# Mixture-of-experts tail: the second product of each expert tile made in column halves of 128 instead of whole rows of 256

## The chip, the cores and the metric

The program runs on one core of one Trainium2 chip. A core has five engines that run side by side, each with its own list of instructions: TensorE (PE) multiplies matrices, VectorE (DVE) and ScalarE (ACT) work element by element, GpSimd (POOL) does odd work and issues some transfers, SyncE (SP) issues most transfers. They meet only at semaphores. A matrix product on TensorE is a pair of instructions: LDWEIGHTS puts a 128x128 operand into the array (rows marked PEld in the profile), MATMUL streams the other operand's columns past it (rows marked PE). The metric is the device time of one execution in microseconds. The kernel before took 1499.8 us (median of two runs, 1498.71 and 1500.89).

## The reference

For 64 sequences of 64 tokens with 256 features, four layers follow one another: a conditional two- or three-product network per sequence, an adapter with one of 16 experts per sequence, a 16-head attention block with feed-forward, and a top-2 mixture of 8 experts. Only the last one bears on the change:

```python
combine = jnp.zeros((N, E), h_flat.dtype).at[jnp.arange(N)[:, None], idx].add(gates)
hid = jax.nn.relu(jnp.einsum('nd,edf->nef', h_flat, exp_w1) + exp_b1)
eout = jnp.einsum('nef,efd->ned', hid, exp_w2) + exp_b2
y = jnp.einsum('ned,ne->nd', eout, combine)
return x + y.reshape(x.shape)
```

Here N = 4096 tokens, E = 8 experts, d = 256 features and f = 1024 hidden units; each token goes to its two best experts.

## The kernel before, in words

The program has three stages. The first one (to about 250 us) does the conditional network, the second one (to about 976 us) the adapter, the attention and the feed-forward network in eight groups of eight sequences, with router and ranking at its end. The third stage, the tail (from about 1000 us), is the mixture of experts, and the change lies in it alone.

Ahead of the tail, every token's row has been scattered twice to `rows_in`, sorted by expert. The tail goes over 71 tiles (`MT`) of 128 rows, each of one expert, with a buffer number `k` that alternates between 0 and 1. For tile t:

- SP loads 1 MB of first weights into `w1slot[k]` and 128 rows into `xs[k]`.
- `lay` on PE transposes the rows (2 matmuls, L1076); DVE copies them to `xsT`.
- `up` on PE makes the first product in plain float32: 8 chunks of hidden units by 2 halves of the features, 16 products of 128 columns (L1088). Each float32 product is two LDWEIGHTS and MATMUL pairs in the trace. ACT adds the bias and applies relu into `hid` (L1135).
- DVE splits `hid` into `hid_h` and `hid_l` (L2013, L2017), a rounded high part and the rest, both of type fp32r, TensorE's reduced float32. The second weights of all experts were split ahead of the tail in the same manner into `w2high` and `w2low`.
- `down` on PE makes the second product out of these parts: for each of the FC = 8 chunks f of hidden units the three terms high by high, high by low and low by high. The 128x128 piece of `hid` is the operand that is loaded, and the weights of one chunk, 128 by 256, are streamed (L1101). An fp32r product is one LDWEIGHTS and MATMUL pair. All 24 accumulate into the 256 columns of one PSUM bank, `bank8(6 + k)`.
- DVE adds the second bias and multiplies by the gate (L2027, L2030), and POOL adds the 128 rows to `sums` by an indirect transfer (L2205). Two transfers of `sums` on SP and two on ACT give the output at the end.

On PE the order is written out: `up(t+1)`, `lay(t+2)`, `down(t)`, and the same again for the next tile. `down(t)` waits for the two parts of the split of tile t (`hid_parted`) and for DVE having read the PSUM bank two tiles back (`y_copied`). The DVE order per tile is `turn(t+2)` (the copy to `xsT`), `part_hid(t+1)`, `take(t)`.

Of the kernel before, what the change touches and what calls it, by code (L numbers as in the profile page):

```python
# [32 lines left out]
B, S, D = 64, 64, 256  # L33
P = 128
DC = D // P
# [6 lines left out]
FC = FF // P  # L42
# [137 lines left out]
def part(i, n, at=0, size=None):  # L180

    size = n if size is None else size
    if isinstance(i, int):
        return slice(i * n + at, i * n + at + size)
    return bass.ds(i * n + at, size)
# [11 lines left out]
def build(nc, t):  # L197

    ctx = ExitStack()
    with ctx:  # L200
        def sb(name, shape, dt=F32, of=ctx):
            return of.enter_context(nc.sbuf_tensor(name, shape, dt))
# [3 lines left out]
        def sem(name):  # L206
            if name not in sems:
                sems[name] = ctx.enter_context(nc.semaphore(name))
            return sems[name]
# [178 lines left out]
        w2low, w2high = (sb(n, [P, NE * FC, D], F32R) for n in ("w2low", "w2high"))  # L388
# [4 lines left out]
        hid_h, hid_l = (sb(n, [P, 2, FC, P], F32R) for n in ("hid_h", "hid_l"))  # L393
# [269 lines left out]
        def _(pe):  # L663
            mm = nc.tensor.matmul
# [35 lines left out]
            ck = lambda c: slice(c * P, (c + 1) * P)  # L700
# [350 lines left out]
            for c in range(DC):  # L1051
                for k in range(2):
                    last = mm(PS[:, c:c + 1], wo[:, k, ck(c)], col("L2_cond_bv", k), start=(k == 0), stop=(k == 1))
# [16 lines left out]
            bank8 = lambda k: (PA if k < 4 else PB)[:, k % 4, :]  # L1070
# [21 lines left out]
            def down(t_, k, first=False):  # L1092

                e = pe.value_load(meta[0:1, 0, part(t_, 1)], min_val=0, max_val=NE - 1)
                if not first:
                    pe.wait_ge(sem("y_copied"), t_ - 1)
                for f in range(FC):
                    if f % 4 == 0:
                        pe.wait_ge(sem("hid_parted"), 2 * t_ + (f // 4 + 1))
                    for n, (h, w) in enumerate(((hid_h, w2high), (hid_h, w2low), (hid_l, w2high))):  # L1100
                        last = mm(bank8(6 + k)[:, 0:D], h[:, k, f, :],  # L1101
                                  w[:, bass.ds(e * FC + f, 1), :].rearrange("p a n -> p (a n)"),
                                  start=(f + n == 0), stop=(f == FC - 1 and n == 2))
                last.then_inc(sem("y_filled"), 1)

            pe.wait_ge(*ub.read(NG + 1, "rk"))
# [7 lines left out]
            for t_ in range(2):  # L1114
                if t_:
                    up(t_ + 1, 1 - t_)
                lay(t_ + 2, t_)
                down(t_, t_, True)
            with pe.Fori(1, (MT - 3) // 2) as j:
                for k in range(2):  # L1120
                    up(2 * j + (k + 1), 1 - k)
                    lay(2 * j + (k + 2), k)
                    down(2 * j + k, k)
            for t_ in range(MT - 3, MT):
                if t_ + 1 < MT:
                    up(t_ + 1, (t_ + 1) % 2)
                if t_ + 2 < MT:
                    lay(t_ + 2, t_ % 2)
                down(t_, t_ % 2)
# [1113 lines left out]
```

## Time and profile before

| what | us |
|---|---|
| median of the runs | 1499.8 |
| profiled execution | 1501.2 |
| its span | 1499.2 |
| outside the span | 2.0 |
| PE busy (MATMUL) | 1244.4 (83%) |
| DVE busy | 848.1 (57%) |
| ACT busy | 625.9 (42%) |
| POOL busy | 544.6 (36%) |
| DMA moved | 159.57 MB |

The profile is of one execution. "Busy" of PE counts each MATMUL from its start to its modelled end, and consecutive ones overlap, so the distance from one start to the next (the pitch below) says more of what a matmul costs than its duration does. The granted clock (PEclk) is a share of TensorE's full 2.4 GHz; the lower level is 0.50.

### The profile page before, as it was taken

The page shows a single profiled execution, that of the slowest core. Times are in us where ns is not written, and L with a number is a line of the kernel's source. Part 1 is how long each engine was busy: PE and PEld are TensorE (multiplying, and loading weights), DVE is VectorE, ACT ScalarE, POOL GpSimd, SP SyncE. Part 2 cuts the span into 40 slices and gives each one's busy share as a digit, 9 for nine tenths or more (in the row PEclk, how much of TensorE's full clock was granted, in tenths as well). Part 3 has the DMA queues.
Part 4 walks back from the last instruction along what each step waited for, and adds up shares of the span by engine and source line. Part 5 has one row for each costly group of instructions (what it writes and reads, how often), then busy time and mean ns, then how long its engine had stood idle before and what let it go on. Part 6 is the DMA issues. An engine that isn't in the chain of part 4 may idle for free.

```text
span 1499.2 us, 33339 instructions
## 1 busy us (share of the span) xinstructions
PE 1244.4 (83%) x9974; PEld 1048.7 (70%) x9975; DVE 848.1 (57%) x2150; ACT 625.9 (42%) x1338; POOL 544.6 (36%) x636
## 2 busy tenths in 40 slices
PE   3598783385989898989899897539999999999993
PEld 3587773153657575756565665339999999999993
DVE  6577774335456858585848574644445444444451
ACT  3355551132747373737364545413333333333331
POOL 4478682213132242434334223332323333233232
PEclk9799996578999999999999998759999999999997
DMA  7311115022223232323204108166666666666664
GB/s 167 92 45 50 42 47 82 27 42 29 43 30 57 29 86 29 85 28 69 43 29 69 43 1 267 59 161 210 183 205 199 187 208 191 194 207 185 203 202 131
DMA packets 152217, 159.57 MB, mean 106 GB/s; under 512 B 81248, under 2 KB 130904, under 8 KB 151960
## 3 DMA queue, kind: packets, MB, share of 16 engines
q1 hardware_dynamic: 132584, 132.56, 32.4%
q0 software_dynamic: 13616, 17.78, 5.8%
q10 hardware_dynamic: 5952, 8.40, 2.0%
q8 instruction: 36, 0.59, 0.2%
q14 instruction: 29, 0.24, 0.1%
HBM read 130.97 MB, written 31.92 MB: 109 GB/s over the span
## 4 chain that ended last, share of the span: by engine, by line
PE 61%; DVE 12%; issue 4%; POOL 3%; ACT 3%; DMA 1%; SPq 1%; POOLq 0%; DVEq 0%; ACTq 0%
PE banks_b L1101 13%; PE banks_a L671 11%; PE banks_a L1088 9%; PE banks_b L1088 8%; PE banks_a L847 4%; PE banks_a L754 3%; PE banks_b L671 2%; PE banks_b L792 2%; PE banks_b L779 1%; PE banks_b L863 1%; DVE more L1590 1%; ACT early L1135 1%; PE banks_a L1076 1%; PE banks_b L771 1%; DVE sc L1519 1%
## 5 line engine op out<-in xcount | busy, mean ns | idle before, releaser
L1101 PE MATMUL banks_b<-w2high,hid_h 128*128 x568 | 166.5, 293 | 0.0
L1101 PE MATMUL banks_b<-w2high,hid_l 128*128 x568 | 160.7, 283 | 0.0
L1101 PE MATMUL banks_b<-w2low,hid_h 128*128 x568 | 160.6, 283 | 0.0
L1135 ACT ACTIVATE hid<-banks_a,b1c 128x128 f32<-128x128 f32 x288 | 82.2, 368 | 181.6 <-PE banks_a L1088 181.6
L1135 ACT ACTIVATE hid<-banks_b,b1c 128x128 f32<-128x128 f32 x280 | 79.9, 369 | 150.1 <-PE banks_b L1088 150.1
L2205 POOL DMA_INDIRECT sums<-ys,idxc x71 | 118.8, 1673 | 55.9 <-POOL idxc L2202 51.2
L1088 PE MATMUL banks_a<-xsT,w1slot 128*128 128x128 f32 x1152 | 136.4, 278 | 0.0
L1088 PEld LDWEIGHTS banks_a<-xsT,w1slot 128*128 128x128 f32 x1152 | 133.8, 195 | 0.0
L1088 PE MATMUL banks_b<-xsT,w1slot 128*128 128x128 f32 x1120 | 130.8, 275 | 0.0
L1088 PEld LDWEIGHTS banks_b<-xsT,w1slot 128*128 128x128 f32 x1120 | 128.2, 192 | 0.0
L847 PE MATMUL banks_a<-late,wff 128*128 128x512 f32 x256 | 123.7, 642 | 1.5 <-ACT early L1135 1.5
L2202 POOL CAST idxc<-sc 128x1 uint32 (+1 forms) x71 | 14.5, 205 | 268.3 <-DMA sums<-ys,idxc 246.1
L2003 DVE COPY xsT<-banks_a 128x256 f32<-128x256 f32 x71 | 30.1, 424 | 143.5 <-PE banks_a L1076 143.5
L1101 PEld LDWEIGHTS banks_b<-w2low,hid_h 128*128 128x128 f32 x568 | 108.6, 191 | 0.0
L1101 PEld LDWEIGHTS banks_b<-w2high,hid_h 128*128 128x128 f32 x568 | 108.5, 191 | 0.0
L1101 PEld LDWEIGHTS banks_b<-w2high,hid_l 128*128 128x128 f32 x568 | 108.5, 191 | 0.0
L2102 POOL TENSOR_TENSOR sc<-sc,smx 128x1024 f32<-128x1024 f32 x32 | 60.2, 1901 | 131.8 <-DVE smx L1525 131.8
L847 PEld LDWEIGHTS banks_a<-late,wff 128*128 128x128 f32 x256 | 52.0, 208 | 63.4 <-issue 60.8
L2017 DVE TENSOR_TENSOR hid_l<-hid,hid_h 128x512 fp32r<-128x512 f32 x142 | 91.4, 684 | 0.0
L2027 DVE TENSOR_TENSOR ys<-banks_b,b2rows 128x256 f32<-128x256 f32 x71 | 30.1, 425 | 82.4 <-PE banks_b L1101 42.5
L1135 ACT ACTIVATE late<-banks_a,colv 128x512 f32<-128x512 f32 x80 | 54.2, 706 | 52.2 <-PE banks_a L671 50.6
L1558 DVE TENSOR_TENSOR dlow<-late,dhigh 128x512 fp32r<-128x512 f32 x16 | 11.1, 692 | 111.7 <-ACT dhigh L1135 111.7
(383 smaller groups left out, 3033.7 us busy)
## 6 DMA issues: line engine op xcount, KB each, us to landing
w1slot<-L_cond_exp_w SPq DMA_DIRECT2D x71, 1024.0 KB, 5.0
early<-fside_Bx16xSxS SPq DMA_DIRECT2D x64, 256.0 KB, 5.4
xs<-rows_in SPq DMA_DIRECT2D x71, 129.0 KB, 4.4
w2raw<-L_cond_exp_w SPq DMA_DIRECT2D x8, 1024.0 KB, 13.2
r_ins<-x SPq DMA_DIRECT2D x72, 64.0 KB, 2.1
early<-x1n SPq DMA_DIRECT2D x8, 512.0 KB, 4.0
sums<-xres SPq DMA_DIRECT2D x8, 512.0 KB, 5.9
x1n<-xmT ACTq DMA_DIRECT2D x36, 64.0 KB, 2.0
```

Source lines behind the costliest of these rows:

```text
L671: last = mm(o, a, b, start=(k == 0), stop=(k == len(pairs) - 1))
L754: last = mm(o, xmT[:, k, b * S:(b + 2) * S], wv[:, k, :], start=(k == 0), stop=(k == 1))
L792: last = nc.tensor.transpose(ub.bank(f"pt{duo}{k}")[:, m * P:(m + 1) * P], sc[:, n // 8, 2 * (n % 8):2 * (n % 8) + 2, :].rearrange("p a b ...
L847: last = mm(ua.bank(f"g{c}"), wf2[:, k, ck(c)], fT[:, k, :], start=(k == 0), stop=(k == FC - 1))
L1088: last = mm(bank8(2 + 2 * k + h)[:, ck(f % 4)], w1slot[k][:, c, ck(f)], xsT[:, k, ck(c)], start=(c == 0), stop=(c == 1))
L1101: last = mm(bank8(6 + k)[:, 0:D], h[:, k, f, :], w[:, bass.ds(e * FC + f, 1), :].rearrange("p a n -> p (a n)"), start=(f + n == 0), stop=( ...
L1135: return nc.scalar.activation(out, src, func, **kw)
L2003: cp(xsT[:, k, :], bank8(k)[:, 0:D]).then_inc(sem("xsT_copied"), 1)
L2017: tt(hid_l[:, k, at, :], hid[:, k, at, :], hid_h[:, k, at, :].bitcast(F32), ALU.subtract)\
L2027: after(tt(ys[:, k, :], bank8(6 + k)[:, 0:D], b2rows[:, bass.ds(e, 1), :].rearrange("p a n -> p (a n)"), ALU.add), "y_biased", t_ + 1)
L2102: g.tensor_tensor(sc[:, pr, :, :], sc[:, pr, :, :], wide, ALU.subtract)\
L2205: g.indirect_dma_start(out=sums, out_offset=bass.IndirectOffsetOnAxis(ap=idxc[:, k:k + 1], axis=0), in_=ys[:, k, :], in_offset=None, compu ...
```

## The change

Only `down` on PE is edited. A loop over the DC = 2 column halves is put around the loop over the chunks. Each pass makes the 24 products for 128 columns of the output, `ck(c)` being columns 128c to 128c + 127. The wait for the split stays in the first pass; the signal `y_filled` still comes behind the last product.

```diff
-                for f in range(FC):
-                    if f % 4 == 0:
-                        pe.wait_ge(sem("hid_parted"), 2 * t_ + (f // 4 + 1))
-                    for n, (h, w) in enumerate(((hid_h, w2high), (hid_h, w2low), (hid_l, w2high))):
-                        last = mm(bank8(6 + k)[:, 0:D], h[:, k, f, :],
-                                  w[:, bass.ds(e * FC + f, 1), :].rearrange("p a n -> p (a n)"),
-                                  start=(f + n == 0), stop=(f == FC - 1 and n == 2))
+                for c in range(DC):
+                    for f in range(FC):
+                        if c == 0 and f % 4 == 0:
+                            pe.wait_ge(sem("hid_parted"), 2 * t_ + (f // 4 + 1))
+                        for n, (h, w) in enumerate(((hid_h, w2high), (hid_h, w2low), (hid_l, w2high))):
+                            last = mm(bank8(6 + k)[:, ck(c)], h[:, k, f, :],
+                                      w[:, bass.ds(e * FC + f, 1), ck(c)].rearrange("p a n -> p (a n)"),
+                                      start=(f + n == 0), stop=(f == FC - 1 and n == 2))
                 last.then_inc(sem("y_filled"), 1)
```

On PE, in the first `down` of the tail, the list of before begins as follows (TENSOR_LOAD and the ISA rows fetch the tile's expert number, ISA and REGISTER_ALU ahead of a matmul work out the address of its weights; 128x256 is the output):

```order
L1094 TENSOR_LOAD sc
L1094 ISA x2
L1101 ISA
L1101 MATMUL banks_b<-w2high,hid_h 128x256
L1101 REGISTER_ALU
L1101 MATMUL banks_b<-w2low,hid_h 128x256
L1101 MATMUL banks_b<-w2high,hid_l 128x256
```

The last five rows stand there eight times, once per chunk. In the changed kernel the same place reads:

```order
L1102 ISA
L1102 MATMUL banks_b<-w2high,hid_h 128x128
L1102 REGISTER_ALU
L1102 MATMUL banks_b<-w2low,hid_h 128x128
L1102 MATMUL banks_b<-w2high,hid_l 128x128
```

These five rows stand there sixteen times, eight for each half: 48 matmuls in place of 24, and 16 pairs of address instructions in place of 8. The line number moves from 1101 to 1102. No instruction of DVE, ACT, POOL or SP is added, taken away or moved. The matmuls are paired with weight loads one to one as before, so there are 48 LDWEIGHTS in place of 24 too.

## Rows read from the trace of the kernel before

**Rows 1.** The page, parts 1 and 2: busy time; 40 slices of the span in tenths.
```profile
span 1499.2 us, 33339 instructions
PE 1244.4 (83%) x9974; PEld 1048.7 (70%) x9975; DVE 848.1 (57%) x2150; ACT 625.9 (42%) x1338; POOL 544.6 (36%) x636
...
PEclk9799996578999999999999998759999999999997
```

**Rows 2.** Windows: stretch, its length, busy us (instructions) per engine, clock, DMA.
```profile
1010.00:1476.00 466.00, 465.87 (x4056) 465.67 (x4054) 226.72 (x558) 158.70 (x557) 145.98 (x208) 1.00 0.65 194
1476.00:1500.00 24.00, 0.00 (x0) 0.00 (x0) 0.78 (x2) 0.00 (x0) 2.39 (x3) 0.58 0.62 186
```

**Rows 3.** The chain that ended last, 1200 to 1215 us: start, us, what.
```profile
1200.15 3.57 PE banks_a L1088 x32
1203.72 0.22 PE banks_a L1076 x2
1203.94 2.87 PE banks_b L1101 x24
1206.81 3.57 PE banks_b L1088 x32
1210.38 0.22 PE banks_a L1076 x2
1210.60 2.87 PE banks_b L1101 x24
```

**Rows 4.** Line L1101: ns min/median/max, first and last start in us, shape.
```profile
L1101 PEldq FUSED_REGOPS  x568: 55/55/65, 1009.3 to 1474.3; - x190
L1101 PEldq ALU_OP  x568: 32/32/36, 1009.5 to 1474.4; - x190
L1101 PEld LDWEIGHTS banks_b<-w2high,hid_h x568: 187/192/193, 1010.5 to 1475.2; 128*128 128x128 f32 x190
...
L1101 PE MATMUL banks_b<-w2low,hid_h x568: 279/283/284, 1010.8 to 1475.5; 128*128 x190
```

**Rows 5.** Timeline of PE, routing products of 8 columns: start, us, what, count.
```profile
653.72 3.57 PE L863 MATMUL banks_b<-wrt,more 128*128 128x8 f32 x16 [2.75 <-DVE more L1593]
...
886.99 1.85 PE L863 MATMUL banks_b<-wrt,more 128*128 128x8 f32 x16
...
948.30 1.85 PE L863 MATMUL banks_b<-wrt,more 128*128 128x8 f32 x16
```

**Rows 6.** Line L863: weight loads and matmuls of 8 columns, ns min/median/max.
```profile
L863 PEld LDWEIGHTS banks_b<-wrt,more x128: 186/333/339, 496.1 to 973.5; 128*128 128x128 f32 x128
L863 PE MATMUL banks_b<-wrt,more x128: 173/361/383, 496.1 to 973.6; 128*128 128x8 f32 x128
```

**Rows 7.** Timeline of PE: fp32r products of 512 columns.
```profile
684.12 0.62 PE L671 MATMUL banks_a<-thigh,wlow 128*128 128x512 f32 x2
684.57 0.62 PE L671 MATMUL banks_a<-thigh,whigh 128*128 128x512 f32 x2
```

**Rows 8.** Windows: the granted clock (before the last two figures) around sparse work.
```profile
648.00:652.00 4.00, 2.97 (x7) 0.95 (x5) 4.00 (x3) 0.50 (x1) 3.64 (x2) 1.00 1.10 133
652.00:656.00 4.00, 2.28 (x11) 2.28 (x11) 3.66 (x13) 0.00 (x0) 0.18 (x1) 0.72 0.00 0
656.00:660.00 4.00, 4.00 (x11) 2.45 (x11) 3.79 (x7) 0.00 (x0) 0.83 (x1) 0.50 0.00 0
...
887.00:888.00 1.00, 1.00 (x11) 1.00 (x9) 0.80 (x2) 0.00 (x0) 0.00 (x0) 1.00 0.00 0
```

**Rows 9.** Timeline, one tile on the other engines: start, us, engine, what, idle before.
```profile
1205.12 1.75 POOL L2205 DMA_INDIRECT sums<-ys,idxc  x1 [0.78 <-POOL idxc L2202]
...
1205.35 1.28 DVE L2017 TENSOR_TENSOR hid_l<-hid,hid_h 128x512 fp32r<-128x512 f32 x2
...
1210.36 0.37 PE L1101 MATMUL banks_b<-w2high,hid_h 128*128 x1
...
1211.30 0.39 SPq L630 DMA_DIRECT2D w1slot<-L_cond_exp_w  x1
```

**Rows 10.** Who waited for whom, the longest: us in total, times, longest.
```profile
POOL idxc L2202 <- DMA sums<-ys,idxc: 246.1, 66, 4.8
```

## The prediction

> **What bounds the kernel now.** I first read where TensorE stands over the whole span: it is busy 83% of 1499.2 us, and its granted clock is full from two thirds of the span on [rows 1]. The change touches only the tail, so next comes the window over it: in the 466 us from 1010 to 1476 us PE is busy for 465.87, at clock 1.00, while DVE has 227 us, ACT 159 and POOL 146, and the DMA engines are used at 0.65 [rows 2]. The chain of waits says the same: it stays on PE, 3.57 us for the 32 float32 matmuls of the first product, 0.22 us for two transposes, 2.87 us for the 24 fp32r matmuls of the second product, then again from the start [rows 3]. That is a period of 6.66 us per tile, and PE waits for nothing in it. What is added to PE in `down` is added to the time, 71 times.
>
> **The pitch now.** 2.87 us over 24 is 119.6 ns from one fp32r matmul of 256 columns to the next. All are at full speed: the medians are 192 ns for a weight load and 283 ns for a matmul, and the longest load takes 193 [rows 4]. These durations overlap, so they are no prices. 256 columns at 2.4 GHz are 106.7 ns; the rest of the 119.6 is about 13 ns. With 512 columns the pitch is (684.57 - 684.12)/2 = 225 ns [rows 7], of which 213.3 are columns. So today the streamed columns could explain the pitch. The question of the case is what a matmul costs when its columns are halved and its weight load is not.
>
> **What the change adds.** Per tile, 24 pairs of load and matmul with 256 columns become 48 pairs with 128 columns. The number of streamed columns, 6144, stays. The number of loads of a 128x128 operand doubles.
>
> The lower bound on a pair comes from the routing products, the rows with the fewest columns: the same 128x128 float32 load, and only 8 columns behind it. At full clock 16 of them take 1.85 us [rows 5], and the last one's own duration is 0.173 [rows 6], so the pitch is (1.85 - 0.17)/15 = 112 ns, while 8 columns are 3 ns. So the load sets a floor of 112 ns. The shortest loads there take 186 ns against 192 in `down` [rows 4, 6]; an fp32r operand is not loaded faster. The float32 matmuls of 128 columns in `up` have a pitch of 3.57/32 = 112 ns too [rows 3]. The upper bound of the expected case is the pitch of today, 119.6 ns: the 8 ns that fp32r has above the float32 pitch stay if they belong to the change of weights, and vanish if they belong to the streaming.
>
> - At 112 ns: 48 x 0.112 = 5.37 us, 2.50 more than 2.87, times 71 is 177 us.
> - At 119.6 ns: 5.74 us, 2.87 more, times 71 is 204 us.
>
> The rows are equally near to either (the one shares the number type, the other the load as the limit), so I take the middle, 116 ns: 48 x 0.116 = 5.55 us, 2.68 more per tile, **+190 us**.
>
> **What else is issued.** The address work doubles: 16 times 55 + 32 ns instead of 8 times [rows 4], 1.39 us per tile on PE's sequencer. It lies beside 5.5 us of matmuls, as 0.70 lies beside 2.87 now, and costs nothing. If the matmul queue ever ran dry, it would cost at most the added 0.70 us per tile, 49 us; the chain shows no such place now. The wait for the split stays in the first pass. The split of a tile ends on DVE at 1205.35 + 1.28 = 1206.63, and its `down` starts at 1210.36 [rows 9]: 3.7 us of slack, which grows, since a longer `down(t)` lies ahead of it. `y_filled` comes later behind the start of `down` by the same 2.7 us; behind it on DVE stand the bias and gate of the tile, then the next copy of `xsT`, which can't be due before the next `up` has passed on PE. POOL waits for its own scatter (246 us in all, up to 4.8 each [rows 10]) with a period of 6.66 us; at 9.3 us it waits longer for DVE, and nobody waits for it. The next first weights are asked for at 1211.30, after `up`, and have a period to land; with 0.65 of DMA used now [rows 2] it becomes about 0.65 x 6.66/9.34 = 0.46. The 24 us after PE's end hold the last scatter and the output and stay as they are [rows 2].
>
> **The sum.** Profiled execution 1501.2 us (span 1499.2 and 2.0 outside), plus 190, is 1691 us. The median of the runs is 1.4 below that execution, so **1690 us** against 1499.8.
>
> **Rivals.**
>
> *The short fp32r matmul runs at float32's price.* No row shows an fp32r matmul below 256 columns. A float32 product of 128 columns takes two pairs, 2 x 112 = 224 ns [rows 3]. If fp32r fell back to that below 256 columns, `down` would take 48 x 0.224 = 10.73 us, 7.86 more, times 71 is 558: **2058 us**. Against it: the built program has one MATMUL per half, encoded as before except for the columns, and the pitches of 256 and 512 columns follow the columns. It can't be excluded. Chance 0.10.
>
> *The clock falls.* For more than half of each tile the array now streams 53 ns out of 116. In this trace the clock fell to 0.72 and 0.50 around the routing products at 653 us, which came after 2.75 us without work; but at 887 us the same products, in a dense stretch, kept 1.00 [rows 5, 8]. If `down` ran at half clock its pitch would be the one seen there, (3.57 - 0.36)/15 = 214 ns: 48 x 0.214 = 10.27, +7.40 x 71 = 525, **2025 us**, and 2350 if `up` fell too (a doubled period of 9.34 us); a clock that falls now and then gives anything between. PE never rests in the tail, so chance 0.05.
>
> *The loads hide: no change.* This is the one that ends on the other side. If the load of an fp32r operand ran wholly beside the previous matmul, whatever its length, the pitch would be half of today's, 59.8 ns, and `down` would take 2.87 us as now: **1500 us**. It decides from a pitch below 68.6 ns on (30 us, 2%, over 71 tiles is 0.42 us; 3.29/48). The 112 ns at 8 columns speak against it, and so does the equal duration of the loads [rows 5, 6]. Chance 0.02.
>
> *The loads hide in part.* Midway between 59.8 and 112, at 86 ns, `down` takes 4.13 us, +1.26 x 71 = 89: **1589 us**. For it speaks only that the 112 ns are of float32 and not of fp32r. Chance 0.02. The Trainium skill has a rule to this effect (TensorE: Matmul & The Clock Gate, section on the back-to-back issue gap): a sustained stream of load and matmul pairs with 128 columns costs about 81 ns per matmul. By it `down` would take an estimated 3.89 us and the kernel an estimated 1572 us. The trace's 112 ns at 8 columns disagree with it for a four-byte operand, so it changes only this rival.
>
> **How the numbers follow.** The expected case has 0.80, the rivals 0.10, 0.05, 0.02 and 0.02, and 0.01 is left for what I don't see. The predicted time is the expected case's, 1690. Its own bounds are 1677 and 1704. The range is 1660 to 1745: down to a load without any overhead (106.7 ns, +160), up to a pitch of 132 ns (+245), which also holds the 49 us of uncovered address work and a clock that falls for a few tiles. It leaves out the two cases near 2050 and the two below 1600. Slower by over 2% (about what a measurement of this kernel can tell from no change) are all but the case of hidden loads: 0.97 slower, 0.02 within 2%, 0.01 faster.
>
> **What would show it.** In the profile after, the chain's piece of 48 second-product matmuls lasts 5.4 to 5.7 us and the period is 9.2 to 9.6 us; the pieces of 3.57 and 0.22 us stay; the tail's window has clock 1.00 and PE without idle time; the weight loads stay at 192 ns, and their pitch is the matmuls' pitch. A piece of 10.7 us at clock 1.00 means the float32 price, a clock below 1.00 the clock rival, a piece near 2.9 hidden loads. The prediction is wrong as a whole if the piece grows and the period doesn't, for then PE was not the bound.

## The result, and the profile after

The changed kernel takes 1672.78 us (median of two runs, 1672.19 and 1673.36) against 1499.8: 1.1163 times the time, 95% interval 1.1127 to 1.12. It is slower by 173 us. The forecast was 1690 (1660 to 1745).

The page's head of the changed kernel: span, busy time and instructions per engine, and the granted clock in 40 slices.

```profile
span 1670.2 us, 37883 instructions
PE 1421.9 (85%) x11678; PEld 1226.1 (73%) x11679; DVE 847.9 (51%) x2150; ACT 625.7 (37%) x1338; POOL 548.8 (33%) x636
...
PEclk9898985789999999999998859999999999999997
```

DVE and ACT are busy for as long as in [rows 1]; PE has 1704 matmuls more, which is 24 x 71. A window inside the tail (stretch, length, PE, PEld, DVE, ACT, POOL, clock, DMA share, GB/s) answers to [rows 2]:

```profile
1006.00:1646.00 640.00, 640.00 (x5737) 640.00 (x5736) 226.17 (x558) 158.60 (x557) 149.94 (x208) 1.00 0.50 141
```

PE never rests in the 640 us, the clock stays at 1.00, and DVE and ACT do the work of before in it. From the first second-product matmul to the last, the tail takes from 1006.6 to 1648.5 us; before it took from 1010.6 to 1475.6, so it grew by 177 us. The chain of waits of the changed kernel, from 1208 us on (start, us, what), answers to [rows 3]:

```profile
1208.16 5.31 PE banks_b L1102 x48
1213.47 3.62 PE banks_a L1088 x32
1217.09 0.22 PE banks_a L1076 x2
1217.31 5.31 PE banks_b L1102 x48
```

The second product took 2.87 us for 24 matmuls and takes 5.31 for 48: 110.6 ns per matmul in place of 119.6. The piece of `up` went from 3.57 to 3.62. The period is 1217.31 - 1208.16 = 9.15 us in place of 6.66, and 2.49 x 71 = 177 us. Inside a `down` the steps are slightly longer than its average: from the second matmul to the last one, in PE's timeline,

```profile
1208.06 0.27 PE L1102 MATMUL banks_b<-w2low,hid_h 128*128 x1
...
1213.20 0.27 PE L1102 MATMUL banks_b<-w2high,hid_l 128*128 x1
```

46 steps take 5.14 us, 112 ns each; so are the 48 + 32 + 2 matmuls of a period on average (9.15/82). The pieces of the chain, 5.31 and 3.62, only put the border between `down` and `up` a little differently. The weight loads did not change in duration, and the matmuls are only 8 ns shorter for half the columns (line L1102, ns min/median/max, to be set beside [rows 4]):

```profile
L1102 PEld LDWEIGHTS banks_b<-w2low,hid_h x1136: 191/192/193, 1006.7 to 1648.3; 128*128 128x128 f32 x190
L1102 PE MATMUL banks_b<-w2low,hid_h x1136: 273/275/278, 1006.7 to 1648.4; 128*128 x190
```

### The profile page after: what moved, and what is told of

It reads as the page before. It is cut to its first block, busy times and chain, and to the rows that moved or that the text cites. A ratio compares the mean times of both kernels' runs of the same rounds, so it can differ in the third digit from the quotient of the medians.

```text
span 1670.2 us, 37883 instructions
## 1 busy us (share of the span) xinstructions
PE 1421.9 (85%) x11678; PEld 1226.1 (73%) x11679; DVE 847.9 (51%) x2150; ACT 625.7 (37%) x1338; POOL 548.8 (33%) x636
## 4 chain that ended last, share of the span: by engine, by line
PE 66%; DVE 10%; issue 4%; POOL 3%; ACT 3%; DMA 1%; SPq 1%; POOLq 0%; DVEq 0%; ACTq 0%
PE banks_b L1102 23%; PE banks_a L671 10%; PE banks_a L1088 8%; PE banks_b L1088 8%; PE banks_a L847 4%; PE banks_a L754 3%; PE banks_b L671 2%; PE banks_b L792 2%; PE banks_b L779 1%; PE banks_b L863 1%; DVE more L1591 1%; ACT early L1136 1%; PE banks_a L1076 1%; PE banks_b L771 1%; DVE sc L1520 1%
## 5 line engine op out<-in xcount | busy, mean ns | idle before, releaser
L1102 PE MATMUL banks_b<-w2high,hid_h 128*128 x1136 | 314.2, 277 | 0.0
L1102 PE MATMUL banks_b<-w2low,hid_h 128*128 x1136 | 312.0, 275 | 0.0
L1102 PE MATMUL banks_b<-w2high,hid_l 128*128 x1136 | 311.9, 275 | 0.0
L1102 PEld LDWEIGHTS banks_b<-w2high,hid_l 128*128 128x128 f32 x1136 | 218.2, 192 | 0.0
L1102 PEld LDWEIGHTS banks_b<-w2low,hid_h 128*128 128x128 f32 x1136 | 218.2, 192 | 0.0
L1102 PEld LDWEIGHTS banks_b<-w2high,hid_h 128*128 128x128 f32 x1136 | 218.0, 192 | 0.0
L2196 POOL COPY b1c<-eb 128x8 f32 x71 | 68.4, 964 | 14.8 <-ACT hid L1136 14.8
```

Source lines behind the costliest of these rows:

```text
L1102: last = mm(bank8(6 + k)[:, ck(c)], h[:, k, f, :], w[:, bass.ds(e * FC + f, 1), ck(c)].rearrange("p a n -> p (a n)"), start=(f + n == 0), ...
L2196: g.tensor_copy(b1c[:, k, :], eb1[:, bass.ds(e * FC, FC)]).then_inc(sem("b1_ready"), 1)
```

## The experiments

The load theory: a pair of weight load and matmul costs at least what the load costs, about 111 ns for a 128-column operand of four bytes. The rivals: the columns are what costs (fp32r streams short rows slowly; called the column theory below), the distance between two matmuls onto the same PSUM columns, a fixed price per matmul, the address instructions.

**The change once more, timed in three rounds** (no edit).

> The changed kernel once more, for a better ratio and for the places outside the tail's 71 periods. In the profile shown after, the period grew from 6.66 to 9.15 us, which is 2.49 x 71 = 177 us, but the time grew by 173. Load theory (every pair of weight load and fp32r matmul costs at least the 111 ns of a 128-column load): 177 us from the tail, so 1671 to 1677. If the missing 4 to 6 us are a real effect of the change outside the periods, the tail's first second-product matmul starts at 1006 to 1007 us again, where the kernel before had 1010.5; if they are scatter between executions, the start varies.

Measured: 1676.16 us, ratio 1.1188 (1.1145 to 1.1231), 176 us more than the 1500.24 of before. The 177 us of the periods explain it. The missing 4 us of the first pair of medians are most likely scatter: the seven runs of the kernel before that were timed here lie between 1492.67 and 1503.36. The sign that was named is no help. The first second-product matmul starts at 1006.2 us here, as expected of a real effect, but at 1010.4 in the next experiment, which has the same matmuls in another order.

**The halves of one operand behind each other.**

```diff
-                for c in range(DC):
-                    for f in range(FC):
...
+                for f in range(FC):
...
+                    for n, (h, w) in enumerate(((hid_h, w2high), (hid_h, w2low), (hid_l, w2high))):
+                        for c in range(DC):
+                            last = mm(bank8(6 + k)[:, ck(c)], h[:, k, f, :],
...
+                                      start=(f + n + c == 0), stop=(f == FC - 1 and n == 2 and c == 1))
```

> The same 48 matmuls of 128 columns per tile, but the two halves of one operand directly behind each other, so that the same 128x128 operand is loaded twice in a row and neighbouring matmuls write different columns of the PSUM bank. Load theory: a load is made each time all the same, pitch 111 ns, piece of 5.3 us, 1673. Rival one (a repeated load is cheap or skipped): pitch near 60 ns, piece of 2.9 us, 1500. Rival two (the 111 ns are the distance at which two matmuls can add to the same PSUM columns): the alternation lifts it, pitch between 60 and 111 ns, below 1640.

Measured: 1675.53 us, ratio 1.1187 (1.114 to 1.1233). The chain has the same pieces, here one of them:

```profile
1202.88 5.31 PE banks_b L1102 x48
1208.19 3.62 PE banks_b L1088 x32
```

A second load of the operand that is already in the array costs what the first does, and the distance in PSUM has no part in it. Both rivals fall.

**Four passes of 64 columns.**

```diff
-                for c in range(DC):
+                for r0, rn_, c0, cn in [(0, P, 64 * c, 64) for c in range(4)]:
...
+                            last = mm(bank8(6 + k)[r0:r0 + rn_, c0:c0 + cn], h[:, k, f, r0:r0 + rn_],
+                                      w[:, bass.ds(e * FC + f, 1), c0:c0 + cn].rearrange("p a n -> p (a n)"),
```

> Four passes of 64 columns, 96 pairs of load and matmul per tile. Load theory: the pitch stays at 111 ns though the columns are halved again, piece of 96 x 0.1106 = 10.6 us, period 14.5, (14.46 - 6.66) x 71 = +554, so 2054. Column theory (128 columns cost 111 ns because fp32r streams short rows at half speed, 0.87 ns per column): 64 columns cost 55 ns, piece of 5.3 us, 1673 as for halves. The clock may fall, since the array streams 27 ns out of 111: then the granted clock of the tail is below 1.00 and the time above 2054.

Measured: 2552.57 us in one run. In the timeline of PE, matmuls at the start and at the end of one `down` (start, us, what):

```profile
1202.39 0.28 PE L1102 MATMUL banks_b<-w2low,hid_h 128*128 x1
...
1203.17 0.28 PE L1102 MATMUL banks_b<-w2high,hid_l 128*128 x1
...
1215.29 0.40 PE L1102 MATMUL banks_b<-w2high,hid_l 128*128 x1
...
1217.21 0.40 PE L1102 MATMUL banks_b<-w2high,hid_l 128*128 x1
```

Seven steps take 0.78 us at the start, 111 ns each: 64 columns cost what 128 cost, as the load theory says, and the column theory falls. Nine steps take 1.92 us at the end, 213 ns each. Between them the granted clock fell (windows of 1 us, the clock ahead of the last two figures):

```profile
1207.00:1208.00 1.00, 1.00 (x12) 1.00 (x11) 0.00 (x0) 0.00 (x0) 0.00 (x0) 1.00 0.87 329
1208.00:1209.00 1.00, 1.00 (x8) 1.00 (x7) 0.00 (x0) 0.00 (x0) 0.00 (x0) 0.57 0.02 8
1209.00:1210.00 1.00, 1.00 (x7) 1.00 (x6) 0.00 (x0) 0.00 (x0) 0.00 (x0) 0.50 0.00 0
...
1222.00:1223.00 1.00, 1.00 (x11) 1.00 (x11) 0.00 (x0) 0.37 (x2) 0.54 (x2) 1.00 0.25 12
```

PE's rows show it busy all the time, with one load after another, and the clock went to its lower level of 1.2 GHz all the same, and came back in the float32 matmuls of `up`. That is the 500 us between the 2054 of the load theory and the measurement: the period is 6.66 + (2552.6 - 1500.2)/71 = 21.5 us on average, of which 14.5 are what it is worth at full clock, and in the windows from 1008 to 2500 us the granted clock is 0.65 to 0.66 on average. At 0.66 a third of these 1500 us is lost, which is the 500.

**Unequal passes.**

```diff
-                for c in range(DC):
+                for r0, rn_, c0, cn in ((0, P, 0, 192), (0, P, 192, 64)) if k == 0 else ((0, P, 0, 240), (0, P, 240, 16)):
...
```

> Two unequal passes: 192 and 64 columns in even tiles, 240 and 16 in odd ones, 48 pairs per tile. Load theory: the pitch is the larger of 111 ns and columns/2.4 plus 13 ns, so 111, 111, 113 and 111 ns; pieces of 5.31 and 5.37 us, 1675. Column theory (a fixed part and a part per column, linear through 111 at 128 and 119.6 at 256, or half speed below 256): 64 and 16 columns are cheaper than 128, by 0.87 ns per column at half speed 192 columns cost 167 ns and 64 cost 55, and 240 cost 209 and 16 cost 14; the four passes then have clearly different pitches.

Measured: 1752.29 us in one run. The chain:

```profile
1205.09 5.27 PE banks_b L1102 x48
1210.36 3.67 PE banks_b L1088 x32
1214.04 0.22 PE banks_a L1076 x2
1214.25 5.28 PE banks_b L1102 x48
1219.54 5.28 PE banks_a L1088 x32
```

Both kinds of `down` have 110 ns per pair on average. In the timeline, 22 steps inside each of the four passes take 2.46 or 2.47 us, 112 ns each, so 240, 192, 64 and 16 columns all cost the load. (By the theory the pass of 240 should have had 113.) The time missed the forecast by 77 us, and again by the clock: here one `up` takes 5.28 us and the one ahead of it 3.67, and in the windows of 1 us the clock is 0.50 from 1220 to 1223. Such an `up` of 5.2 to 5.3 us comes in some tiles and not in others all through the tail. Over the 719 us from 1010 to 1729 the clock averages 0.89, so 0.11 x 719 = 79 us of it are lost, about the 77 that the forecast missed.

**All four parts in bf16, in halves and whole.** The parts are rounded more coarsely. The halves:

```diff
-        w2low, w2high = (sb(n, [P, NE * FC, D], F32R) for n in ("w2low", "w2high"))
+        w2low = sb("w2low", [P, 2 * NE * FC, D], BF16)
+        w2high, w2end = (sb(n, [P, NE * FC, D], BF16) for n in ("w2high", "w2end"))
...
-        hid_h, hid_l = (sb(n, [P, 2, FC, P], F32R) for n in ("hid_h", "hid_l"))
+        hid_h, hid_l = (sb(n, [P, 2, FC, P], BF16) for n in ("hid_h", "hid_l"))
...
+                                      w[:, bass.ds(e * (2 * FC if n == 1 else FC) + f, 1), c0:c0 + cn].rearrange("p a n -> p (a n)"),
```

(`w2low` is twice as long as it need be, since it lies in place of the raw weights.)

> The halves of the change with all four parts (hid_h, hid_l, w2high, w2low) held in bf16 instead of fp32r, which rounds the parts more coarsely: 48 pairs per tile as in the change, but the loaded operand is two bytes wide. The bf16 weight loads of this trace take about 98 ns against 192, and bf16 pairs of 8 columns stand 25 ns apart. Load theory: the floor is gone, the pitch is 128 columns (53 ns) plus 3 to 13 ns, 57 to 66 ns; piece of 2.7 to 3.2 us, time 1490 to 1523. Rival (what costs is the number of matmuls and their address work, whatever is loaded): pitch 111 ns, piece of 5.3 us, 1673.

Measured: 1566.56 us, ratio 1.0458 (1.0428 to 1.0487). Neither expectation was met. The floor of 111 ns is gone, as the load theory says, but the time is 44 us above its upper end. The chain shows two pieces that were not there before, the gap marked issue and an `up` of 3.83:

```profile
1204.79 0.22 PE banks_a L1077 x2
1205.01 3.40 PE banks_b L1103 x48
1208.41 0.03 issue
1208.44 3.83 PE banks_a L1089 x32
1212.27 0.22 PE banks_a L1077 x2
1212.49 3.32 PE banks_b L1103 x48
1215.81 0.41 issue
```

In the timeline of PE the first 24 matmuls of a `down` stand 56 ns apart. In its second half the pitch has a pattern:

```profile
1213.98 0.23 PE L1103 MATMUL banks_b<-w2low,hid_h 128*128 x1
1214.04 0.22 PE L1103 MATMUL banks_b<-w2high,hid_l 128*128 x1
1214.10 0.23 PE L1103 MATMUL banks_b<-w2high,hid_h 128*128 x1
1214.23 0.23 PE L1103 MATMUL banks_b<-w2low,hid_h 128*128 x1
```

The steps are 60, 60 and 130 ns, and the long one stands in the same place of every three, ahead of the product with `w2low`. There are two address instructions for three matmuls, ahead of this product and of the one with `w2high` and `hid_h`. The starts of the weight loads show both: `w2low` at 1213.97 us, `hid_l` at 1213.99, `hid_h` at 1214.10, `w2low` at 1214.22. A load behind an address instruction comes 0.12 us after the last such load, and the third one follows at once, so three matmuls take 0.25 us. On PE's sequencer, and among the weight loads (line L1103):

```profile
L1103 PEldq FUSED_REGOPS  x2272: 46/53/65, 1005.6 to 1540.2; - x190
L1103 PEld LDWEIGHTS banks_b<-w2high,hid_h x1136: 95/97/100, 1006.8 to 1540.2; 128*128 128x128 bf16 x190
```

The last address instruction starts at 1540.2 us, where the last loads start. In the fp32r halves the last ones start at 1646.3 and 1646.5, with the last load at 1648.4, so there the sequencer was 2 us ahead. Here it has no lead left at the end of a `down`.

**The same without address instructions.** The theory that came out of it was that the sequencer can't keep up. Every tile now uses the second weights of expert 0, so the choice of the expert in the second product is left out.

```diff
-                                      w[:, bass.ds(e * (2 * FC if n == 1 else FC) + f, 1), c0:c0 + cn].rearrange("p a n -> p (a n)"),
+                                      w[:, f, c0:c0 + cn],
```

> The bf16 halves once more, with the second weights of expert 0 for every tile: the choice of the expert in the second product is left out, and with it all address instructions between the matmuls; loads, matmuls and waits stay. In the bf16 halves 48 pairs took 3.3 to 3.4 us (70 ns each) and a gap marked issue of 0.41 us stood behind them; their pitch was 55 ns at first, and later 60 ns except where an address instruction stands, where it was 130. Theory (TensorE's sequencer can't keep up: address instructions stand in its stream between ever shorter matmuls): piece of 48 x 0.056 = 2.7 us, no gap, the 32 matmuls of the first product back at 3.57 us, period 6.5, time 1485 to 1495. Rival (bf16 pairs of 128 columns can't be sustained faster than 70 ns): no change against 1567.

Measured: 1488.75 us in one run. The chain:

```profile
1203.88 2.68 PE banks_b L1103 x48
1206.56 3.63 PE banks_a L1089 x32
1210.19 0.22 PE banks_a L1077 x2
1210.40 2.68 PE banks_b L1103 x48
```

48 pairs take 2.68 us, 56 ns each, the gap is gone, and the period is 6.52 us. So with bf16 operands it was the address instructions that held the halves back. What halving costs beside them is read against bf16 with whole rows, further below: 2.62 us for 24 pairs and 3.57 for the `up` behind them, where the halves have 2.68 and 3.63. That is 0.11 us per tile, and 1489 us in one run against 1481. The `up` did not come back to the expected 3.57.

> The changed kernel (fp32r, halves) with the second weights of expert 0 for every tile, so without address instructions; the choice of the expert in the second product is left out. Load theory: the address work was hidden behind the loads, piece of 5.31 us and period of 9.15 as before, 1673 to 1677. If the address work had a part in the 111 ns, the piece shortens, by up to 16 x 87 ns = 1.4 us, down to 1577.

With fp32r (the same edit on the changed kernel) the address instructions were hidden: 1674.74 us in one run, the piece is still the 5.31 us of the changed kernel.

```profile
1201.10 5.31 PE banks_b L1102 x48
1206.42 3.62 PE banks_b L1088 x32
```

**Half the operand loaded.** Rows 64 to 127 of each tile are left out of the second product.

```diff
-                for c in range(DC):
+                for r0, rn_, c0, cn in [(0, 64, 0, D)] if k == 0 else [(0, 64, 128 * c, 128) for c in range(2)]:
...
+                            last = mm(bank8(6 + k)[r0:r0 + rn_, c0:c0 + cn], h[:, k, f, r0:r0 + rn_],
```

> Leaves out rows 64 to 127 of each tile in the second product: only 64 columns of hid are loaded. Even tiles stream 256 columns (24 pairs), odd tiles twice 128 (48 pairs). Load theory: a load's price goes with its columns, 53 + 4 = 57 ns for 64, so that 256 streamed columns cost 107 to 120 ns as before (piece 2.6 to 2.87 us) and 128 cost 57 to 66 ns (piece 2.7 to 3.2 us); time 1490 to 1512. Rival (a fixed price of about 111 ns for every fp32r pair, however much is loaded): odd tiles have pieces of 5.3 us, +1.22 x 71 = +87, 1587.

Measured: 1524.69 us in one run. The chain over two tiles:

```profile
1200.29 3.04 PE banks_b L1102 x48
1203.32 0.39 issue
1203.71 3.81 PE banks_b L1088 x32
1207.74 2.74 PE banks_b L1102 x24
1210.48 3.57 PE banks_a L1088 x32
```

With 64 columns loaded, 48 pairs of 128 streamed columns take 3.04 us, 63 ns each, where they took 111 with 128 loaded. In the timeline the 36 steps from 1200.18 to 1202.34 us are 60 ns each, and only the last ones of the piece are longer. The number type and the streamed columns are those of the changed kernel, so a fixed price per fp32r matmul is excluded. (Half the rows of the output go too; that they are not the cause is what the bf16 runs say, which write all of them.) With 256 streamed columns the pitch is 114 ns, where it was 119.6 with 128 loaded. The time is 13 us above the expected range, by the gap of 0.39 and the longer `up` behind the 48 short pairs. Both are the pieces that vanished with the address instructions in bf16; here they were not taken away, so for this kernel that reading is by likeness only.

**Versions that should gain.** First the kernel before with bf16 parts and whole rows of 256:

> The kernel before (256 columns, 24 pairs) with the four parts in bf16. Of today's pitch of 119.6 ns 106.7 are columns. bf16 matmuls of 512 columns elsewhere in the trace have 217 ns, 3.5 above their columns. Load theory: pitch 110 ns, piece of 2.65 us instead of 2.87, -0.22 x 71 = -16 us, 1484. If the 13 ns above the columns belong to any matmul that accumulates there, nothing changes: 1500.

Measured: 1481.24 us, ratio 0.988 (0.9858 to 0.9902): 1.2% faster than the kernel before, with coarser parts; that is clear of the noise, but under 2%. The chain has pieces of 2.62 us, 109 ns per pair:

```profile
1207.25 2.62 PE banks_b L1102 x24
1209.87 3.57 PE banks_b L1089 x32
1213.67 2.62 PE banks_b L1102 x24
```

Second, fewer and longer matmuls in fp32r:

```diff
+        w2both = sb("w2both", [P, 2, NE * FC, D], F32R)
...
+                    mm(bank8(6 + k)[:, 0:2 * D].rearrange("p (b n) -> p b n", b=2), hid_h[:, k, f, :], both,
+                       start=(f == 0), stop=False)
+                    last = mm(bank8(6 + k)[:, D:2 * D], hid_l[:, k, f, :],
...
+                after(tt(ys[:, k, :], bank8(6 + k)[:, D:2 * D], ys[:, k, :], ALU.add), "y_biased", 2 * t_ + 2)
```

> The opposite of the change: hid_h is loaded once per chunk and streams w2low and w2high as one matmul of 512 columns into the whole PSUM bank, then hid_l streams w2high (256) onto its upper half; VectorE adds the halves with one more operation per tile. 16 pairs per tile instead of 24. Load theory: 8 x (225 + 119.6) = 2.76 us per tile instead of 2.87, -0.11 x 71 = -8 us, 1492; the extra VectorE operation (0.43 us) is hidden in its 3.3 us of slack per tile, except 0.6 us at the very end. Rival (the columns alone count): no change, 1500. Rival (the longer way of VectorE holds up the next tile): slower, up to 1530.

Measured: 1496.59 us, ratio 0.998 (0.9964 to 0.9996). The medians are 2.3 us apart where 8 were expected, and the interval only just excludes no change. The period is 6.60 us in place of 6.66: in the timeline the eight pairs of 512 and 256 columns stand 353 ns apart, in place of three times 119.6 = 359, where 345 were expected. Leaving out a load that a long matmul hides gains nearly nothing.

## Why the prediction was right, and where it was off

*What bounds the kernel.* Right: PE had no idle time in the tail, and what the period gained, 2.49 us, came out 71 times in the time.

*The floor of 112 ns.* Right, and shown: taken from products of 8 columns at full clock [rows 5], it held for 16 to 240 columns, with the halves in either order, was gone with half the operand loaded (60 ns), and with two-byte operands (56 ns). One reading behind it compared unlike figures: 186 ns was the shortest load of 8 columns and 192 the median of `down`, whose shortest is 187 [rows 4, 6]. The loads are equal either way.

*The size.* Here is the step that was off: "so I take the middle, 116 ns" gave 2.68 us per tile and 190 us in all; it measured 2.49, which the chain puts down as 2.44 us to `down` (110.6 ns per pair) and 0.05 to the `up` behind it. The lower bound, 112 ns and 177 us, was the right value. (48 x 0.116 is 5.57 and not 5.55, which is the middle of the two sums, and the float32 rival's 48 x 0.224 is 10.75 and not 10.73; neither moves a time by more than 1.5 us.) The 8 ns that fp32r at 256 columns has above the float32 pitch are not paid on top of the load. They do not belong to the streaming alone: with half the operand loaded 256 columns cost 114 ns, with bf16 109. What they consist of stays open. The prediction came out 17 us too high by taking the middle, and most of the 17 is this term (0.19 x 71 = 13); the rest is within the scatter, since the repetition came to 1676.

*The address work.* "It costs nothing" holds for the change: the run without these instructions has the same 5.31 us. The cover named for it was the 5.5 us of matmuls, and the bf16 halves show that it costs something when that cover gets thinner: 1567 against 1489 us, 78 us. The 49 us that the prediction allowed for are no measure of this, since the second address instruction of the bf16 version is of the longer kind (a median of 53 ns in place of 32) and the 49 counted the added half only.

*The other engines.* Right; no new wait on PE. The DMA share fell to 0.50, where 0.46 was worked out.

*The rivals.* The float32 price did not appear, nor did hidden loads. The clock rival did not appear for halves, where the clock stays at 1.00, but one more halving brings the clock down though PE never rests, and the step is then the 213 ns that the prediction had priced at 214. What it is in those passes that brings the clock down, no run here separates. "PE never rests in the tail" was no good reason to give this rival a small chance; that it stayed away from the halves was in part luck. The 81 ns of the Trainium skill (TensorE: Matmul & The Clock Gate, section on the back-to-back issue gap) are met by no run here: four-byte operands have 111 ns, two-byte ones 56, or 70 with the address instructions.

## What to carry to other kernels

In this kernel a matmul that loads its own operand pays about the larger of two prices, the streamed columns or the load. Read the load's price from the products with the fewest columns in the same trace at full clock, and then cut the streamed side only as far down as that. Splitting a product whose columns just cover its load nearly doubles its cost, here from 2.87 to 5.31 us. When a cheaper operand type takes that floor away, look at the sequencer next: instructions between the matmuls that were free before may then be on the path.

## What the runs showed of the hardware

- In a stream of pairs a load of 128 columns costs 111 to 112 ns for fp32r, also when the same operand is in the array already, and one of 64 columns 60 ns or less. The Trainium skill gives columns / 1.2 GHz (TensorE: Matmul & The Clock Gate, section on LDWEIGHTS), an estimated 107 and 53 ns; the runs are 5 and at most 7 ns above that.
- A bf16 load is shorter than an fp32r one of the same shape, 97 ns against 192 by duration.
- The clock can fall while PE has loads and matmuls back to back: to 0.50 in the kernel with passes of 64 columns, to 0.50 at times in the one with unequal passes, and not in the one with passes of 128.
- Address instructions between matmuls cost nothing that can be seen with the matmuls 111 ns apart (5.31 us per `down` with and without them). With bf16 matmuls 56 ns apart, two of them per three matmuls bring the three from 168 to about 250 ns once the sequencer has no lead left.
